# A selective-scan stage: side projections ahead of the closing sum on TensorE, softplus pieces one unit later on GpSimd

## The edit

On TensorE, in the units that begin a half (0 and 16 of a group), the last sum of the half before was issued ahead of the unit's side work; now it comes behind it, as in all other units. On GpSimd the first piece of splitting B and C moves from unit 17 to 18, and the four lost parts and the four positive parts each move one unit later.

```diff
                 for n in range(total):
                     if n + 2 < total:
                         spread_b(n + 2)
-                    ends = n % STATES == 0
-                    if n and ends:
-                        add_up(n - 1)
                     beside(n)
-                    if n and not ends:
+                    if n:
                         add_up(n - 1)
                 add_up(total - 1)
...
                     if g + 1 < GROUPS:
-                        if at in (17, 20):
-                            rest(g + 1, (at - 17) // 3)
-                        if at in (18, 20, 22, 24):
-                            lost_part(g + 1, (at - 18) // 2)
+                        if at in (18, 20):
+                            rest(g + 1, (at - 18) // 2)
                         if at in (19, 21, 23, 25):
-                            positive_part(g + 1, (at - 19) // 2)
+                            lost_part(g + 1, (at - 19) // 2)
+                        if at in (20, 22, 24, 26):
+                            positive_part(g + 1, (at - 20) // 2)
                         if at in (27, 28):
                             step(g + 1, at - 27)
```

## The program it belongs to

```python
xz = x @ in_proj_w.T;  x_in, z = split(xz)            # 512 channels each
x_in = silu(causal_conv4(x_in) + conv_b)
dbc = x_in @ x_proj_w.T                                # delta_in 512, B 16, C 16
delta = softplus(delta_in @ dt_proj_w.T + dt_proj_b)
for t in tokens:                                       # h: 512 channels x 16 states
    h = exp(delta_t * A) * h + delta_t * B_t * x_t
    y_t = sum_over_states(h * C_t) + D * x_t
return (y * silu(z)) @ out_proj_w.T
x = layernorm(x + result)
```

## Where the time went without the edit

| what | value |
|---|---|
| median of 3 runs | 2895.68 us (2893.84 to 2896.23) |
| the profiled execution's own time | 2895.68 us |
| span of the profiled execution | 2893.5 us |
| PE, DVE, ACT, POOL busy over the whole span | 80%, 54%, 33%, 27% |
| stretch 2168 to 2288 us, about one group of the stage | PE 114.26 us, DVE 110.28 us, ACT 73.86 us, POOL 98.37 us, granted clock 0.98 |

### One profiled run, no edit

The page is one execution under the profiler, slowest core; times in us unless marked ns, Lnnn a source line. Parts: engine busy times, 40 slices in busy tenths (PEclk is TensorE's granted clock), DMA queues, the critical chain, the costliest instruction groups (busy, mean ns, idle before and its releaser), DMA issues. The chain is left out here.

```text
span 2893.5 us, 37652 instructions
## 1 busy us (share of the span) xinstructions
PE 2322.5 (80%) x14323; PEld 1529.5 (53%) x14323; DVE 1561.0 (54%) x3086; ACT 945.0 (33%) x1419; POOL 795.6 (27%) x592
## 2 busy tenths in 40 slices
PE   6978749874995865995658867897899997768998
PEld 5755535553884754884335654583334343354554
DVE  3865854464224672013663453235899999835553
ACT  3423313220112341221223321113775665413441
POOL 1121311133003101002001013004787989601221
PEclk9989969996997877997779988998999999978999
DMA  4225010004852004552000001482110110010000
GB/s 147 67 71 196 23 48 1 1 16 156 272 178 68 30 8 187 191 191 75 26 0 23 1 1 58 141 246 79 46 59 15 44 34 26 0 48 1 8 8 15
DMA packets 103794, 203.24 MB, mean 70 GB/s; under 512 B 8832, under 2 KB 79744, under 8 KB 97728
## 3 DMA queue, kind: packets, MB, share of 16 engines
q1 hardware_dynamic: 95936, 179.85, 18.7%
q0 software_dynamic: 7680, 20.98, 2.2%
HBM read 142.99 MB, written 57.80 MB: 69 GB/s over the span
## 5 line engine op out<-in xcount | busy, mean ns | idle before, releaser
L3467 POOL TENSOR_TENSOR l_attn_ring<-l_attn_ring,l_attn_c_rows 128x1024 f32<-128x1024 f32 x128 | 301.6, 2356 | 86.0 <-DVE l_attn_ring L3356 86.0
L3356 DVE TENSOR_TENSOR_SCAN l_attn_ring<-bank,l_attn_ring 128x512 f32<-128x512 f32 x256 | 299.2, 1210 | 22.9 <-ACT bank L3242 18.4
L3086 PE MATMUL bank<-l_attn_ring,identity 128*128 128x512 f32 x512 | 253.3, 618 | 35.5 <-POOL l_attn_ring L3467 28.5
L160 PE MATMUL bank<-x_features,weights 128*128 128x512 f32 x544 | 255.3, 614 | 24.0 <-ACT x_features L3206 8.7
L3242 ACT ACTIVATE bank<-l_attn_step,l_attn_minus_exp_a_log 128x508 f32<-128x508 f32 x256 | 173.5, 685 | 161.9 <-DVE l_attn_ring L3356 161.3
L160 PEld LDWEIGHTS bank<-x_features,weights 128*128 128x128 f32 x544 | 104.5, 195 | 150.7 <-issue 127.9
L3086 PEld LDWEIGHTS bank<-l_attn_ring,identity 128*128 128x128 f32 x512 | 96.9, 196 | 152.0 <-issue 105.2
L3662 PE MATMUL bank<-l_ffn_hidden_parts,l_ffn_sign_weights 128*128 128x512 bf16 x768 | 166.4, 379 | 0.0
L454 DVE TENSOR_REDUCE negmax_slots<-bank 128x16 f32<-128x2048 f32 x48 | 109.8, 2287 | 96.1 <-PE bank L346 95.8
L3350 DVE TENSOR_TENSOR l_attn_ring<-l_attn_step_times_input,bank 128x1024 f32<-128x1024 f32 x128 | 153.4, 1199 | 3.4 <-PE bank L3072 1.5
L3662 PEld LDWEIGHTS bank<-l_ffn_hidden_parts,l_ffn_sign_weights 128*128 128x128 bf16 x768 | 75.2, 98 | 89.9
(11 more groups left out here) (640 smaller groups left out, 4499.7 us busy)
## 6 DMA issues: line engine op xcount, KB each, us to landing
l_attn_tile_weights<-l_ffn_experts SPq DMA_DIRECT2D x15, 2180.0 KB, 8.9
ffn_experts_tile_weights<-l_ffn_experts_experts SPq DMA_DIRECT2D x23, 1024.0 KB, 5.7
expert_slots<-zeros SPq DMA_DIRECT2D x8, 2048.0 KB, 13.5
l_attn_c_rows<-state_outputs SPq DMA_DIRECT2D x64, 256.0 KB, 3.1
l_ffn_tile_weights<-l_ffn_experts SPq DMA_DIRECT2D x23, 512.0 KB, 4.7
expert_slots<-zeros SPq DMA_DIRECT2D x1, 5888.0 KB, 28.4
l_ffn_experts_tile_x<-expert_slots SPq DMA_DIRECT2D x23, 256.0 KB, 5.3
expert_slots<-l_ffn_experts_tile_y SPq DMA_DIRECT2D x23, 256.0 KB, 5.7
```

What stands on the lines that cost most here:

```text
L160: mm = pe.matmul(out, w[:, f, m * P:(m + 1) * P], src[:, f, :], start=start and f == 0, stop=stop and f == k - 1)
L3086: mm = pe.matmul(net.banks[SUMS[j]][:], net.ident[:], ring[n % 4][:, j, :], start=s == 0, stop=s == STATES - 1)
L3356: nc.vector.tensor_tensor_scan(ring[n % 4][:, j, :], net.banks[DECAY[j]][:], ring[n % 4][:, j, :], 0.0, ALU.mult, ALU.add).then_inc(state_ ...
L3467: tt(ring[n % 4][:], ring[n % 4][:], c_row[:, n % STATES, :].unsqueeze(1).broadcast_to([P, 2, T]), ALU.mult).then_inc(out_ready, 1)
```

## Expected

The prediction took VectorE to set the pace in the scan stage, about 3.54 us a unit. Added delays of 9 + 9 + 1 = 19 us, less 1 us for overlap, gave 2914 us, range 2902 to 2923.

## Measured

New time over old: 1.0065, so slower.

| | before | changed |
|---|---|---|
| median | 2895.95 us (2893.84 to 2896.34, 4 runs) | 2914.11 us (2913.6 to 2915.8, 4 runs) |
| ratio | | 1.0065, 95% interval 1.0048 to 1.0083 |
| profiled execution, own time | 2895.68 us | 2888.5 us |
| its span | 2893.5 us | 2886.4 us |

The account below looks back on a forecast made before the run.

Parts of the forecast that it names:

- The closing sum on TensorE: Half end at unit 16: 3.60 us step projection goes first, VectorE waits longer, 2 us in group 0; sum 9 us.
- The other half ends: On TensorE, the work moved ahead is half as long there, and group 3 has none: nothing added.
- The lost part on GpSimd: Unit 26: ScalarE's logarithm waits for the fourth lost part, 3.0 us later; three groups, 9 us.
- the small term: On ScalarE: first positive part, one unit later, may hold up a step some 0.5 us per group; 1 us summed.
- What comes back: In the scan stage's sum: 1 us taken off for waits that now overlap.
- The way to the other side: Earlier step projection to ScalarE halves VectorE's 17.1 us decay waits, hiding both delays: 2888 us; faster by over 0.2%: 0.04.

## Review

### Why the forecast of 2914 us held, and which of its terms were off

The main cause of the measured 18.2 us is that two pieces of work on which the busiest engine waits were issued later on engines that work in order. VectorE fills the scan stage: 1.20 us and 2.34 us in a unit. The change gave it no work and took none away; it made it stand still longer in ten units. First to last scan grew by 17.7 us, from 488.0 to 505.7 us. With TensorE's order changed alone it grew by 8.6 us, with GpSimd's alone by 10.3 us.

**The closing sum on TensorE: right.** The forecast held that TensorE, not GpSimd, ends the gating's wait, so that the 3.60 us step projection, put ahead of the closing sum, would be paid almost in full in two groups and by 2 us in the first. The change of TensorE's order alone took 7.4 us more than the kernel before (ratio 1.0033), and its trace shows 2.10, 3.44 and 3.43 us, 9.0 us against the 9 us forecast. In group 1 the gating's wait grew from 2.27 to 5.70 us. The forecast's estimate for the first group rested on the missing output projections, after which TensorE is not as far behind. The trace shows the slack: the gating began there without a wait before and with one of 1.98 us after. That the missing projections are its reason was not tried.

The Trainium skill, "PSUM — Partial Sum Buffer", section "Engine vs sequencer instructions", says that matmuls start and complete in program order and that the queues of the other three engines are strict FIFO. The trace agrees: in the changed kernel the sum begins at 2207.91 us, right behind the projection that began at 2204.48 us, although GpSimd had finished its input at 2199.54 us.

**The other half ends: right.** Where a group begins, the work moved ahead is 1.88 us of input projection and TensorE is not behind. With the new order only there the stage took 488.1 us against 488.0 us.

**The lost part on GpSimd: mechanism right, size too large.** The forecast took 3.0 us in each of three groups from the end of the piece in its new place. Measured were 2.5 us each, 7.4 instead of 9 us. The sum had kept GpSimd's lag of before: there its product of unit 25 began 0.77 us after VectorE's product of unit 26 (2259.79 against 2259.02 us), now only 0.18 us after it (2243.41 against 2243.23 us). The lag shrank because VectorE itself had stood still longer at unit 23. The scans of that unit in group 1, before and then changed:

```profile
2249.69 2.34 DVE L3356 TENSOR_TENSOR_SCAN l_attn_ring<-bank,l_attn_ring 128x512 f32<-128x512 f32 x2 [0.68 <-ACT bank L3242]
2233.91 2.34 DVE L3353 TENSOR_TENSOR_SCAN l_attn_ring<-bank,l_attn_ring 128x512 f32<-128x512 f32 x2 [1.31 <-ACT bank L3239]
```

GpSimd's product of unit 23 began 3.00 us after these scans before (2252.69 us) and 2.41 us after them now (2236.32 us); up to unit 22 its lag is the same in both. So in groups 1 and 2 some 0.6 us of the forecast 3.0 us was paid at unit 23 instead, where it counts in the small term below. That the fourth lost part alone carries the 2.5 us was tried: put back one unit, with everything else as changed, it brought the scan's wait in group 1 from 4.70 back to 2.22 us, and took the 2.5 us away in all three groups.

The Trainium skill, "ScalarE: Activation LUTs", section "What ACT_TABLE_LOAD costs", gives a load about 1283 ns and a drain of some 1380 ns beside it. The trace agrees on the load, 1.28 us. It shows no drain here: in the kernel before, the copy ahead of the load of unit 26 ended at 2260.40, the load ran from 2260.42 to 2261.70, and the logarithm began at 2261.71 us. The measurement decides.

**The small term: too small, and incomplete.** For a positive part that holds up ScalarE the forecast named 0.5 us in each of three groups, but put 1 us in the sum. Measured were 0.6 us in each of groups 1 and 2. In group 1, ScalarE waits 0.55 us for that part before it takes the third step projection:

```profile
2229.33 0.69 ACT L3187 ACTIVATE l_attn_exp_minus_abs<-bank,weights 128x512 f32<-128x512 f32 x1 [0.55 <-POOL l_attn_positive_part L3418]
```

In group 0, 1.8 us arose at units 20 and 21 from a piece that the forecast left out of its sum, as the trace is read: the first split of B and C, moved from unit 17 to 18. Behind it waits a cast on ScalarE, and behind that the decays of unit 20. The changed kernel's timeline:

```profile
2087.39 1.14 POOL L3440 TENSOR_TENSOR ctx_tokens<-ctx_tokens,l_attn_b_and_c_parts 32x512 f32<-32x512 f32 x1
...
2088.57 0.62 ACT L3171 CAST l_attn_b_and_c_part<-ctx_tokens 32x512 bf16<-32x512 f32 x1 [2.79 <-POOL ctx_tokens L3440]
...
2090.51 2.34 DVE L3353 TENSOR_TENSOR_SCAN l_attn_ring<-bank,l_attn_ring 128x512 f32<-128x512 f32 x2 [0.92 <-ACT bank L3239]
```

In groups 1 and 2 nothing is added at these units. VectorE computes the layer-norm statistics there, 2.7 us in which ScalarE can catch up; that this is the reason was not tried. In all the small term was 3.0 us, not 1 us.

**What comes back: size near, reason wrong.** The forecast took off 1 us for waits that overlap. No such overlap shows: either part alone adds the same at its own units as the two do together. What came back is 1.7 us in units 9 to 16 of group 1 in the changed kernel, 0.3 us with TensorE's order changed alone, and nothing with GpSimd's order changed alone or with the fourth lost part put back. It goes with the granted clock of TensorE in units 2 and 3 of that group. Here are the 4 us that begin 8 us behind the group's first scan, before and then changed:

```profile
2165.21:2169.21 4.00, 4.00 (x6) 1.47 (x6) 3.33 (x4) 3.26 (x7) 2.21 (x3) 0.57 0.02 4
```

```profile
2147.08:2151.08 4.00, 4.00 (x11) 1.72 (x11) 3.33 (x4) 3.27 (x7) 2.21 (x3) 1.00 0.01 4
```

TensorE is busy throughout both stretches. It gets through 6 instructions at a mean of 0.57, mostly the lower of its two levels (1.2 and 2.4 GHz), and through 11 at 1.00, the upper one. In the 4 us ahead of them it was busy 2.06 us before and only 1.20 us in the changed kernel, where the clock did not fall. From there on it has no idle time up to unit 16 in either kernel. Its first convolution begins 19.6 us after the group's first scan before, 17.9 us in the changed kernel, and 19.3 us with TensorE's order changed alone, where the clock was 0.78 in the same 4 us. With the fourth lost part put back it was 0.59, and nothing came back. The wait for the spread row of B, 1.5 us before and absent in the changed kernel, is where VectorE gets most of this. No run held the clock, so this link is read from the traces and not tried. Why the clock stayed up in one execution is not shown, so this term may well differ from run to run.

**The way to the other side: wrong.** It supposed that an earlier step projection would relieve ScalarE and halve the waits for the decays. With TensorE's order changed alone those waits were 17.1 us, exactly as before: ScalarE did get the projection earlier (in group 1 it waited 3.28 us for it instead of 5.00), but those waits sit at other units: 6.5 us of them at unit 27, behind the table load and the logarithm, and the rest at units 2, 7, 14, 23 and 31.

The terms were 9, 9, 1 and -1 us in the forecast and 8.9, 7.4, 3.0 and -1.7 us in the changed kernel's trace. The total, 18 against 17.7 us, is closer than its parts: an error of +1.6 us in one and of -2.0 us in another cancel. In groups 1 and 2 that is partly one delay paid at another unit. That group 0's 1.8 us and the clock's 1.7 us nearly offset each other is luck.

### What to carry to other kernels

When one engine is full, read for each of its waits which instruction ended it, and then look at what stands ahead of that instruction in its own engine's order. Side work put there can cost nearly its whole length if that engine is behind, and nothing if it has slack: the 3.60 us projection at the half's end cost 3.4 us in two groups and 2.1 us in the first, and the 1.88 us one at the group's start cost nothing. A piece that another engine's logarithm, table load or cast waits for has a deadline; a shift by one unit of about 3.5 us cost 2.5 us each time where the slack was gone. Check every moved piece for its reader, also the small ones: 1.8 us arose behind a 1.14 us subtraction. And when two delays follow each other on one chain, the first can use up part of the second: work them out in order, not each against the old timeline.

### What was not expected of the hardware

Unchanged code ahead of the scans took 24 us less in one execution. Between 1800 and 1820 us TensorE was busy 19.16 instead of 15.09 us at a granted clock of 1.00 instead of 0.76. In the kernel before and in all four experiments VectorE waited 18.2 to 21.7 us there, by the profile for a transfer; in that one execution it did not. Why the transfer was in time once is not shown. Such a stretch makes the span of a profiled execution misleading by more than the effect under study.

The length of the stage itself, first to last scan, was the steadier measure: the parts measured alone, 8.6 and 10.3 us, add up to 18.9 us, and the whole change to 17.7 us. Most of that difference is what came back in group 1, 1.7 us in one execution and 0.3 us in the other.
